# Moving VectorE's sum of the query's squares behind the output's addition of the next unit

**Profile.** One profiled execution on the slowest core, in us unless ns is written; L12 is line 12 of the kernel. 1 busy time (PEld: TensorE's weight loads), 2 busy tenths in 40 slices (PEclk: granted clock), 3 DMA queues, 4 the chain that ended last, 5 costly groups with the idle time before them and its releaser, 6 DMA issues.

```text
span 812.5 us, 12057 instructions
## 1 busy us (share of the span) xinstructions
PE 738.4 (91%) x3764; PEld 581.2 (72%) x3764; DVE 573.1 (71%) x1111; ACT 438.1 (54%) x840; POOL 311.0 (38%) x368
## 2 busy tenths in 40 slices
PE   3956758999899998999989999899999999999997
PEld 3624347777667776678776777777888888888886
DVE  4979565679856788577896887776666666566665
ACT  2678444766657666566675665544434343333332
POOL 4135645459745687456874666300000000000000
PEclk9969868999999999999999999999999999999999
DMA  7800000000000000000001000125333333333321
GB/s 265 335 0 2 13 1 1 1 1 2 1 14 0 0 0 0 13 0 0 0 0 39 1 1 1 40 69 162 94 121 114 121 96 116 117 118 101 107 80 53
DMA packets 24942, 44.65 MB, mean 55 GB/s; under 512 B 2704, under 2 KB 9680, under 8 KB 24656
## 3 DMA queue, kind: packets, MB, share of 16 engines
q1 hardware_dynamic: 23376, 43.72, 16.6%
q10 hardware_dynamic: 1536, 0.56, 0.3%
HBM read 43.09 MB, written 1.18 MB: 54 GB/s over the span
## 4 chain that ended last, share of the span: by engine, by line
PE 66%; DVE 21%; ACT 5%; issue 5%; DMA 1%; DVEq 0%; SPq 0%; ACTq 0%
PE ps L892 14%; PE ps L894 13%; PE ps L893 13%; PE ps L1083 4%; PE ps L1085 4%; PE ps L1084 4%; DVE nmx L1629 3%; PE ps L1212 3%; PE ps L1142 3%; PE ps L1154 3%; DVE paT_lo L1545 3%; PE ps L1188 2%; DVE qf L1708 1%; DMA X<-in_x 1%; ACT pa L729 1%
## 5 line engine op out<-in xcount | busy, mean ns | idle before, releaser
L892 PE MATMUL ps<-lnT_hi,W_hi 128*128 128x512 f32 x272 | 106.0, 390 | 0.0
L562 POOL TENSOR_TENSOR pa<-pa,rin 128x384 f32<-128x384 f32 (+1 forms) x64 | 61.0, 953 | 117.6 <-DVE rin L1647 117.5
L893 PE MATMUL ps<-lnT_lo,W_hi 128*128 128x512 f32 x272 | 105.8, 389 | 0.0
L894 PE MATMUL ps<-lnT_hi,W_lo 128*128 128x512 f32 x272 | 105.8, 389 | 0.0
L836 ACT ACTIVATE aT_hi<-aT 128x512 fp32r<-128x512 f32 x68 | 43.0, 632 | 109.5 <-DVE aT L1572 109.4
L723 ACT ACTIVATE paT_hi<-ps 128x512 fp32r<-128x512 f32 x112 | 62.9, 597 | 67.6 <-PE ps L1212 67.4
L729 ACT ACTIVATE pa<-ps,nbq,qsc 128x384 f32<-128x384 f32 (+1 forms) x128 | 91.9, 730 | 5.7 <-DVE nbq L1636 5.7
L1545 DVE TENSOR_TENSOR paT_lo<-ps,paT_hi 128x512 fp32r<-128x512 f32 x112 | 73.3, 680 | 18.1 <-ACT paT_hi L723 18.1
L1545 DVE TENSOR_TENSOR aT_lo<-aT,aT_hi 128x512 fp32r<-128x512 f32 x68 | 47.1, 693 | 47.2 <-ACT aT_hi L836 47.2
L1831 DVE TENSOR_TENSOR hT<-hT,cb 128x512 f32<-128x512 f32 x64 | 44.3, 692 | 41.1 <-ACT hT L830 38.2
L1212 PE MATMUL ps<-identf,pa 128*128 128x128 f32 x448 | 62.8, 277 | 10.9 <-DVE paT_lo L1545 10.4
(11 more groups left out here) (259 smaller groups left out, 1853.6 us busy)
## 6 DMA issues: line engine op xcount, KB each, us to landing
cb<-c_rows SPq DMA_DIRECT2D x64, 256.0 KB, 3.5
kst<-in_experts SPq DMA_DIRECT2D x34, 384.0 KB, 3.0
wq_raw<-in_wq SPq DMA_DIRECT2D x1, 2048.0 KB, 13.0
wo_raw<-in_wo SPq DMA_DIRECT2D x1, 2048.0 KB, 19.4
X<-in_x SPq DMA_DIRECT2D x4, 256.0 KB, 4.7
ctxT<-in_ctxT_in SPq DMA_DIRECT2D x1, 1024.0 KB, 11.8
ctx_sb<-in_ctx_in SPq DMA_DIRECT2D x1, 1024.0 KB, 13.7
out_dram<-X SPq DMA_DIRECT2D x4, 256.0 KB, 2.5
```

The costliest lines, as they stand in the source:

```text
L562: nc.gpsimd.tensor_tensor(pa[:, s, i, 0:n], pa[:, s, i, 0:n], rin[:, s, i:i + 1].to_broadcast([P, n]), ALU.mult).then_inc(pn_done, 1)
L892: mm(out, lhs[0], rhs[0], start=start, stop=False)
L893: mm(out, lhs[0], rhs[1], start=False, stop=False)
L894: return mm(out, lhs[1], rhs[0], start=False, stop=stop)
```

**Starting point.**

| what | value |
|---|---|
| median of 3 runs | 813.84 us (813.52 to 814.15) |
| profiled execution, own time | 814.27 us |
| its span in the trace | 812.5 us |
| mean granted TensorE clock | 0.974 of full speed |
| PE busy | 738.4 us (91%) |
| DVE busy | 573.1 us (71%) |
| ACT busy | 438.1 us (54%) |
| POOL busy | 311.0 us (38%) |
| chain that ended last | PE 66%, DVE 21%, ACT 5%, issue 5% |

**Computes.**

```python
def rms_norm(x, w, eps=EPS):
    var = jnp.mean(jnp.square(x), axis=-1, keepdims=True)
    return x * jax.lax.rsqrt(var + eps) * w
q = (x @ wq).reshape(B, L, NUM_HEADS, HEAD_DIM)
q = rms_norm(q, q_norm_w)
k = rms_norm(k, k_norm_w)
k_ctx = rms_norm(k_ctx, k_norm_w)
q = q * cos + rotate_half(q) * sin
k = k * cos + rotate_half(k) * sin
k_full = jnp.concatenate([k_ctx, k], axis=1)
...
scores = jnp.einsum('blhd,bmhd->bhlm', q, k_full) * scale + mask
probs = jax.nn.softmax(scores, axis=-1)
out = jnp.einsum('bhlm,bmhd->blhd', probs, v_full)
out = out.reshape(B, L, NUM_HEADS * HEAD_DIM)
return out @ wo
...
x = x + jnp.tanh(g_xattn[1]) * _L1_xattn_ref(_layernorm(x, axis=-1), ctx_2048, ...)
```

**Patch.** A function `square_sum(jq)` holds the wait for ScalarE's square and VectorE's sum by head for unit jq. Before, the sum for unit j+3 was the work near the end of unit j. After, it is issued in unit j for unit j+2, behind the output's addition and in front of the third remainder of the probabilities. In the three units that fill the pipeline it stays where it was, except in the last of them, whose sum goes to unit 0 of the first batch.

```diff
+                def square_sum(jq):
+                    v.wait_ge(q_sq, UB * b + jq + 1)
+                    nc.vector.tensor_reduce(qss[:, jq % 4, :], heads(qsq[:, :]), AX.X, ALU.add).then_inc(qss_done, 1)
+
...
                     if old and j >= 1:
                         add_output(j - 1)
+                    if old and s2:
+                        square_sum(j + 2)
                     if old:
                         probs(j, 2)
...
                     if j == UB - 1 and old and new:
                         value_rests()
-                    if s3:
-                        v.wait_ge(q_sq, u + 4)
-                        nc.vector.tensor_reduce(qss[:, (j + 3) % 4, :], heads(qsq[:, :]), AX.X, ALU.add).then_inc(qss_done, 1)
+                    if s3 and not old and j < UB - 1:
+                        square_sum(j + 3)
```

**Outcome.** Change in run time: +1.3%.

| | before | after |
|---|---|---|
| median | 813.9 us | 824.49 us (822.6 to 826.22, 4 runs) |
| ratio | | 1.0126, 95% interval 1.010 to 1.0151 |
| profiled execution, its span | 814.27 us, 812.5 us | 825.52 us, 823.7 us |
| mean granted TensorE clock | 0.974 | 0.962 |
| DVE busy | 573.1 us | 585.9 us |

The instructions are the same in number. But VectorE is busy for 12.8 us more, with the same work: some of its instructions take longer. And TensorE's clock, full from 138 us on through the attention before, has four stretches at half in it after: around 209, 315, 419 and 485 us.

The account below looks back on a forecast made before the run. The prediction took TensorE to set the pace for most units in the second cross attention's loop. From gains of 1.2 to 2.4 us it took 1.6; 813.84 less 1.6 gave 812.2 us, range 809.6 to 814.4 us.

Parts of the forecast that it names:

- where VectorE works without a gap, the order changes and the amount doesn't: nothing gained: Around 290.28 us in unit 4, VectorE has no idle time; moving the reduction there was claimed to gain nothing.
- its sign: Whole kernel: forecast faster by 1.6 us; chance 0.47 of over 0.2% faster, 0.43 within 0.2%, 0.10 of over 0.2% slower.
- at the end of a batch the maxima start up to 0.6 us earlier, three times 0.3 to 0.6 us gained: Chain from ScalarE's square to TensorE's turn at 339.53 us: three such places plus about one in the last batch, 1.2 to 2.4 us.
- GpSimd gets the sum late, its normalisation of the probabilities slips behind, and VectorE's last remainders come 0.6 us late where TensorE waits: Sum about 5 us later; remainders 0.6 us late in one or two units of each of four batches, 816 us.
- The reading of idle time: From 110 to 500 us, VectorE idles 24.4 us before the sum; most of the idle time that goes away lies beside the path.

**Why the prediction was wrong.**

**The main cause of the loss: VectorE's and GpSimd's products hold each other up.** In unit 5 of the eight units of each loop batch the moved sum stands between the output's addition and VectorE's products for the next batch's keys. It puts these 0.59 us later behind the output's addition, deeper into GpSimd's row of products. There the two engines block each other, one instruction in turn: VectorE's product by the key scale takes 1.74 us (before 1.19), the one by cosine 1.21 (0.68), the shift by the maximum, two numbers for each partition, 1.23 (0.51). All changed durations of VectorE's instructions in the stretch together grow by 2.54 us. The distance from unit 5's output addition to unit 6's grows from 12.34 to 14.89 us, 7.65 us in three batches. With one reduction of 0.67 us added at that place to the kernel before, and no sum moved, the distance was 14.89 us too and the kernel took 824.5 us, against 813.4 in the same session (8.9 of these 11 us lie in the attention by the traces, 1.8 ahead of it, where the kernels are the same). With unit 5's sum and those of the last batch put back, and the others, 22 of 30, left moved, the distance was 12.34 us and the kernel took 814.2 us, like before. With GpSimd's five products of unit 6 left out, the gap between the two kernels was 3.7 us in place of 10.6.

**The second part.** In each loop batch the delay leaves TensorE idle for 3.50 us, and behind that its granted clock is 0.50: products of 0.39 us took 0.63 us. From unit 6's addition to unit 7's this and what else is there add 1.63 us in three batches; how much of it is the clock alone was not separated.

**The last batch.** There the additions come 3.34 us later over seven distances; with its sums put back, two of these fell from 11.01 and 14.66 us to 10.31 and 12.59, as before. The sum stands in front of the third remainder of the probabilities, and TensorE waits 1.53 us for that in place of 0.94. After:

```profile
482.88 0.67 DVE L1712 TENSOR_REDUCE qss<-qsq 128x4 f32<-128x512 f32 x1
483.48 0.67 DVE L1545 TENSOR_TENSOR paT_lo<-ps,paT_hi 128x512 fp32r<-128x512 f32 x1
...
484.21 1.12 PE L1039 MATMUL ps<-identf,lnT 128*128 128x128 f32 x4 [1.53 <-DVE paT_lo L1545]
```

and before:

```profile
474.87 0.66 PE L1039 MATMUL ps<-identf,lnT 128*128 128x128 f32 x4 [0.94 <-DVE paT_lo L1545]
```

The changed kernel without GpSimd's five products in the loop has the same last batch. There this wait was 1.52 us too, but the clock stayed full, and the 14.66 us were 13.19. So 1.47 us of it go with the half clock.

**The step "where VectorE works without a gap, the order changes and the amount doesn't: nothing gained".** This step failed, and cost the prediction its sign. It took VectorE's durations as fixed, so that equal instructions in another order take equal time. The trace of the kernel before held the warning: the product by the key scale had 1.19 us in one place and 0.69 us in another, the shift 0.51 and even 1.36 us against a median of 0.16. What such a stretch costs hangs on what GpSimd does at the same moment: here 2.55 us a batch more for the same instructions, where the prediction had nothing.

**The step "at the end of a batch the maxima start up to 0.6 us earlier, three times 0.3 to 0.6 us gained".** The first half held, the gain didn't reach TensorE. After:

```profile
339.87 1.22 DVE L1629 TENSOR_REDUCE nmx<-ps 128x2 f32<-128x1024 f32 x1 [1.54 <-PE ps L1203]
341.20 0.56 DVE L1636 TENSOR_TENSOR nbq<-nmx,qsc 128x2 f32<-128x2 f32 x1
341.69 1.21 DVE L1629 TENSOR_REDUCE nmx<-ps 128x2 f32<-128x1024 f32 x1
```

and before:

```profile
335.02 1.21 DVE L1629 TENSOR_REDUCE nmx<-ps 128x2 f32<-128x1024 f32 x1
336.34 0.17 DVE L1636 TENSOR_TENSOR nbq<-nmx,qsc 128x2 f32<-128x2 f32 x1
336.46 1.23 DVE L1629 TENSOR_REDUCE nmx<-ps 128x2 f32<-128x1024 f32 x1
```

Counted from the last remainder of the values (332.38 us before, 337.64 after), the first maxima start at 2.23 in place of 2.64 us, 0.41 earlier. The shift then takes 0.56 in place of 0.17 us, 0.39 more, as it now meets GpSimd's products, and the second maxima start at 4.05 in place of 4.08. TensorE's turn of the query is at 7.11 in place of 7.15 us. That agrees with the kernel in which unit 5's sum and those of the last batch are put back and the others stay moved: ratio 1.0004, no gain.

**The step "GpSimd gets the sum late, its normalisation of the probabilities slips behind, and VectorE's last remainders come 0.6 us late where TensorE waits", named as the strongest risk.** Its price of 816 us was the low end of its own terms: 0.6 us in one or two units of four batches is 2.4 to 4.8 us, that is 816.2 to 818.6 us, still 5.9 us or more under what was measured. So that the kernel could get slower was foreseen with a chance of 0.10, but not by this mechanism. Remainders 0.6 us late are real in the last batch, and there because the sum stands right in front of them on VectorE. That the scale comes late isn't what costs the time. GpSimd now waits 88.9 us for the sums, but this takes the place of its wait for the reciprocals (108.5 us before, 38.7 after). Putting one late sum of each loop batch, unit 6's, back to its old place gave 825.5 us, nothing; with 22 of the 30 sums still late the kernel took 814.2 us, and with no sum late but one reduction added it took 824.5.

**The reading of idle time.** That most of VectorE's 24.4 us of idle time in front of the sum, from 110 to 500 us, lie beside the path was right: in the kernel that took 814.2 us they were down to 5.5 us, and nothing was gained that can be measured.

**What to carry to other kernels.**

When an instruction is moved on VectorE, look at GpSimd's timeline beside it: equal work in another order isn't equal time where VectorE reads two tiles of SBUF beside GpSimd's products. An instruction of two numbers for each partition that takes 0.5 or 1.36 us in some places and 0.15 us in others marks such a place, and 0.6 us of shift there can cost four times that. A cheap test is a harmless reduction added where the moved one would land, with nothing else changed; and a delay that leaves TensorE idle can have a stretch at half clock added on top, here behind 3.50 us and at one place behind 1.53 us.

**What was not expected of the hardware.**

- Blocking between VectorE and GpSimd went in turns and for whole instructions here, however small the one that waits: a shift of 0.15 us stayed for 1.23 us, until GpSimd's product of 1.89 us had ended.
- A power of GpSimd didn't block. In the kernel before, VectorE's two-tile instructions (the query's addition and the split of the rows) took 0.69 and 0.68 us during a power of 2.91 us:

```profile
294.10 2.91 POOL L542 TENSOR_TENSOR krs<-kve,minus_half 128x16 f32<-128x16 f32 x1
...
294.18 0.69 DVE L1708 TENSOR_TENSOR qf<-qf,qt 128x512 f32<-128x512 f32 x1
294.79 0.68 DVE L1545 TENSOR_TENSOR lnB_lo<-lnB,lnB_hi 128x512 fp32r<-128x512 f32 x1
```

- Not only instructions that read two tiles are held up. VectorE's normalisation of the rows, one tile and two numbers for each partition, takes 0.41 us where GpSimd is idle; in the kernel before it took 1.07 us from 467.58 us on, 0.15 us past the end of a GpSimd product of 1.05 us that had begun at 467.45.
- The same idle time of TensorE at the same place of the last batch, 1.53 and 1.52 us, was followed by a granted clock of 0.50 in the kernel after and of 1.00 in the run without GpSimd's products. In the changed kernel itself another idle time of 1.52 us, until 509.25 us, left the clock at 1.00. What decides between them was not tried.
